# TensorE products without readers, ahead of and within the expert phase of an attention and mixture-of-experts kernel

**Trace summary.** How to read it: one execution, slowest core, us unless ns; L and a number is a source line. 1 busy time by engine, 2 the same in 40 slices (tenths; PEclk the granted TensorE clock), 3 DMA queues, 4 the chain that set the end, 5 groups by cost and what they waited for, 6 DMA issues and landing times. The chain is left out here.

```text
span 1687.0 us, 42231 instructions
## 1 busy us (share of the span) xinstructions
PE 1607.3 (95%) x12580; PEld 1278.5 (76%) x12581; DVE 1250.7 (74%) x5313; ACT 1008.1 (60%) x3110; POOL 286.5 (17%) x377
## 2 busy tenths in 40 slices
PE   5999999999999999999999999999999999994885
PEld 4778777888777877778788778777888787873664
DVE  5677878777777778777787777778777777774663
ACT  4666666566656656656565656566566656652663
POOL 1001111111111111111011011111110111112776
PEclk9999999999999999999999999999999999997998
DMA  7740000000000000000000000000000000002761
GB/s 213 223 140 26 25 26 20 26 26 20 26 19 26 20 26 25 20 26 26 21 24 23 23 20 26 25 26 20 26 26 20 26 19 20 13 14 87 211 181 40
DMA packets 69294, 77.67 MB, mean 46 GB/s; under 512 B 10983, under 2 KB 63373, under 8 KB 69265
## 3 DMA queue, kind: packets, MB, share of 16 engines
q1 hardware_dynamic: 61010, 60.17, 12.8%
q0 software_dynamic: 7680, 16.93, 2.8%
q10 hardware_dynamic: 576, 0.23, 0.0%
HBM read 47.61 MB, written 33.88 MB: 48 GB/s over the span
## 5 line engine op out<-in xcount | busy, mean ns | idle before, releaser
L674 ACT ACTIVATE Sm<-Sm,mneg 128x128 f32<-128x128 f32 (+1 forms) x1024 | 455.7, 448 | 373.6 <-DVE mneg L907 372.8
L907 DVE CUSTOM_DVE_ANT_0 Sm<-psS,MK 128x128 f32<-128x128 f32 (+1 forms) x1024 | 304.5, 354 | 123.8 <-PE psS L521 114.0
L548 PE MATMUL psO<-PT,V 128*64 128x256 f32 x2048 | 277.5, 392 | 2.4 <-ACT PT L667 2.0
L521 PE MATMUL psS<-KT,QT 64*128 64x128 f32 (+1 forms) x2048 | 238.5, 351 | 4.1 <-DVE mneg L907 2.6
L532 PEld LDWEIGHTS psT<-ident,Sm 128*128 128x128 f32 x1536 | 163.7, 141 | 98.7 <-issue 98.1
L532 PE MATMUL psT<-ident,Sm 128*128 128x128 f32 x1536 | 224.6, 283 | 0.0
L548 PEld LDWEIGHTS psO<-PT,V 128*64 128x64 f32 x2048 | 124.3, 136 | 123.9 <-issue 74.6
L667 ACT ACTIVATE PT<-psT 128x768 f32<-128x768 f32 x256 | 205.3, 802 | 6.7 <-PE psT L532 2.5
L674 ACT ACTIVATION_READ_ACCUMULATOR Sm<-Sm,mneg 128x1 f32 x1024 | 195.6, 191 | 0.0
L924 DVE TENSOR_TENSOR Sm<-Sm,rinv 128x512 f32<-128x512 f32 x256 | 192.8, 753 | 0.0
L396 POOL DMA_INDIRECT lists<-stg,lrow x64 | 76.6, 1197 | 623.3 <-DVE lrow L860 613.5
(11 more groups left out here) (155 smaller groups left out, 2958.2 us busy)
## 6 DMA issues: line engine op xcount, KB each, us to landing
lists<-pad SPq DMA_DIRECT2D x8, 1560.0 KB, 16.3
XS<-lists SPq DMA_DIRECT2D x48, 260.0 KB, 3.0
x_in<-in_x SPq DMA_DIRECT2D x32, 256.0 KB, 2.7
ctx_in<-in_ctx SPq DMA_DIRECT2D x32, 256.0 KB, 2.8
xr<-in_x SPq DMA_DIRECT2D x32, 256.0 KB, 2.7
W2R<-in_L_ffn_weights SPq DMA_DIRECT2D x1, 2048.0 KB
out<-Y,tok POOLq DMA_INDIRECT x96
W2R<-in_L_xattn_Wq SPq DMA_DIRECT2D x1, 1024.0 KB, 9.3
```

The source lines that it names most:

```text
L521: last = nc.tensor.matmul(psS[:, side, o:o + (it + 1) * P], QT[rows, p, it * P:(it + 1) * P], KT[rows, p, 0:(it + 1) * P], start=True, sto ...
L548: last = nc.tensor.matmul(psO[DH * side:DH * side + DH, 0:N], V[:, t, DH * h:DH * h + DH], PT[:, side, cols], start=(t == 0), stop=(t == 1))
L674: nc.scalar.activation(v, v, ACT.Exp, bias=mneg[:, p % 2, k:k + 1], scale=-1.0, accum_out=rsum[:, p % 2, k:k + 1]).then_inc(s_exp, 1)
L907: nc.vector.tensor_tensor_reduce(out=Sm[:, p % 4, side, cols], in0=psS[:, side, cols], in1=MK[:, cols], scale=-SCALE, scalar=3e38, op0=ALU ...
```

**Timings so far.**

| what | value |
| --- | --- |
| time, median of 3 | 1689.29 us (1687.95 to 1690.51) |
| the profiled execution | 1688.71 us, its span 1687.0 us |
| TensorE matmul busy over the span | 1607.3 us (95%) |
| TensorE busy in stretches of 10 us, 1570 to 1660 us | 81% to 94% |
| GpSimd busy in the same stretches | 76% to 78% |
| granted TensorE clock 1535 to 1548 us | 0.50 |
| granted TensorE clock 1551 to 1554 us, 1560 to 1660 us | 0.95, 1.00 |

**Task.**

```python
x = x + _L0_xattn_ref(_layernorm(x), ctx_1024, ctx_1024, Wq, Wk, Wv, Wo, bo, mask)   # 16 heads of 64
...
logits = x_flat @ router_w.T + router_b            # x_flat: _layernorm(x), 8192 tokens x 256
routed_idx = jnp.argmax(logits, axis=-1)           # 32 experts
def expert_mlp(w1, b1, w2, b2):                    # 256 -> 64 -> 256
    h = jax.nn.relu(x_flat @ w1 + b1)
    return jax.nn.relu(h @ w2 + b2)
...
x = x + y_all[routed_idx, jnp.arange(n)]
```

**Change tried.** TensorE gets products whose results nobody reads. Behind the last routing product of the first block come 42 of 512 columns in fp32r. In the second block, behind the transposition of the owner table, come 6 of 512 columns in float32. In `hid` comes one of 384 columns in float32, into columns of the PSUM bank that the hidden layer leaves free; the wait for that bank moves ahead of it.

```diff
@@ -626,6 +626,10 @@
             logits(B - 1, psR[1])
             ranks(B - 1)
 
+            for _ in range(42):
+                nc.tensor.matmul(psR[0][:, :], Woh[:, 0:1, 0:P].rearrange("p a d -> p (a d)"),
+                                 Wh["q"][:, 0:1, 0:512].rearrange("p a n -> p (a n)"), start=True, stop=True)
+
@@ -1183,6 +1187,9 @@
                 pe.wait_ge(s_own, B)
                 nc.tensor.transpose(psR[1][0:1, 0:P], owner[:], ident[:]).then_inc(s_te_pe, 1)
+                pe.wait_ge(s_w1r, 16)
+                for _ in range(6):
+                    nc.tensor.matmul(psR[0][:, :], ident[:], W1R[:, 0:4, 0:P], start=True, stop=True)
                 pe.wait_ge(s_row, 1)
@@ -1197,11 +1204,12 @@
                 def hid(i, u, free=True):
+                    if free:
+                        pe.wait_ge(s_h, U * i + u - 1)
+                    nc.tensor.matmul(psH[u % 2][:, P:4 * P], ident[:], W1R[:, 0:3, 0:P], start=True, stop=True)
                     pe.wait_ge(s_xht, U * i + u + 1)
                     for t in range(2):
                         pe.wait_ge(s_w1[t], U * i + u + 1)
-                    if free:
-                        pe.wait_ge(s_h, U * i + u - 1)
                     for c in range(KD):
```

**Estimate beforehand.** TensorE and GpSimd were taken as nearly level in the expert phase. 33 us added, less 10 recovered and 6.5 slack, gives 16 to 17; 1689.3 + 16.5 + 2 is about 1707 us, 8 in 10 between 1698 and 1718.

**After the run.** The edit cost 0.52% of the run time.

The changed kernel takes 1698.69 us (median of 8, 1696.07 to 1698.93) against 1689.20 us (8 runs of the kernel before beside it). The ratio is 1.0052, 95% interval 1.0041 to 1.0063: slower by some 9 us. The profiled executions, whose times are 1697.1 and 1688.7 us, lie 8.4 us apart. The prediction had the side right and the size wrong: 1707 us, with a range from 1698 to 1718 and a rise twice as large as the real one.

A forecast was written before the change was run, and what follows sets the result against it.

The forecast's parts named there:

- GpSimd set the end before: Expert phase: GpSimd's last write starts at 1677.86 us, TensorE's last output product at 1667.97, about 10 us earlier.
- the direct path: End of the expert phase: time from TensorE's last output product to GpSimd's last write, some 3.3 us.
- slack: Expert phase: what TensorE can lose before the end moves, 6 to 7 us over 48 pairs, taken as 6.5.
- the product's own time: Each pair of the expert phase: 384 float32 columns take about 0.70 us, 33 us over 47 pairs.
- how much idle time of TensorE the product takes up: Expert phase: of 33 us added, 10 us recovered from idle time, given 12.4 us of output products waiting for issue.
- The rival in the forecast: Expert loop: sequencer sets the pair's time, product hides entirely, 1688 us; held unlikely (0.03 same, 0.03 faster).
- the drains between groups: Expert loop, in the rival: gaps between TensorE's groups that, with idle time, hide the 0.7 us product entirely.
- the hand-over: Change of blocks before the expert phase: 42 fp32r and six float32 products, with the clock's gain +1 to +3 us.
- the clock gave back: First pairs of the expert phase: running at the full clock was worth 1 to 1.5 us.

**Why the side was right and the size wrong.**

**The main cause.** The product of 384 columns for each pair makes TensorE, which had been just faster than GpSimd, the slower of the two. TensorE's pair went from 2.465 us on average to a gapless 2.76 us, while GpSimd's two writes take 2.56 us, or 2.59 on average before. In the loop the two had been nearly level (2.54 us a pair on TensorE); over the last eight pairs TensorE took 2.10 us a pair, and there GpSimd fell behind. The last write moved by 8.3 us, and the median time rose from 1689.2 to 1698.7 us. With the same product cut to 256 columns the pair took 2.55 us and the time was 1688.3 us beside 1688.3 for the kernel before. With 128 columns it was 1689.4 beside 1688.9. Without the products ahead of the expert phase, but with this one, it stayed at 1698.6 us.

**Right: GpSimd set the end before, and its lead hides part of TensorE's loss.** The last write started 9.9 us behind the last output product, and the forecast took 3.3 us of that as the direct path and 6.5 us as slack. The last output product moved by 12.6 us and the last write by 8.3, so 4.3 us were hidden. Two things make it less than 6.5. The direct path is 4.0 us: the first write of a pair starts 2.7 us behind its output products and the second 1.28 us behind the first. And the last two pairs have less work on TensorE (intervals of 2.30 and 1.21 us against GpSimd's 2.56), so GpSimd falls 1.6 us behind again: its last write starts 5.55 us behind the last output product. In the kernels that write only one tile of each pair, where there is no such cover, the same change cost 18.0 us, from 1673.3 to 1691.3; 4.9 us of that come from the kernel before, whose output products were closer together there.

**Right: the product's own time.** It was forecast at 0.70 us and occupies 0.74 us between starts, in sum 34 us where the forecast had 33.

**Wrong: how much idle time of TensorE the product takes up.** The forecast counted 33 us of added work and 10 us of it recovered from idle time, since the output products showed 12.4 us of waiting for issue in 98 us. The mechanism it gave was right: the new product gives the array work while registers are loaded. There are 46 of these products between the first and the last output product, 46 x 0.74 = 34 us, and yet that stretch grew by only 11.9 us, from 115.9 to 127.7. So 22.2 us were recovered, and not 10. This is the step that failed: the term was less than half of what it should have been. With 22.2 in place of 10 and 4.3 in place of 6.5, the sum is 34.0 - 22.2 - 4.3 = 7.5 us, plus 0.8 for the later first product, or 8.3 us, which is what the last write moved. The forecast's own sum, 1689.3 + 16.5 + 2, is 1707.8 and was given as about 1707.

The starts show what the 22 us are. 18 us are the step from `hid` to the output products, 0.97 us on average before and 0.58 after. 4 us lie ahead of `hid`: before, it started 0.56 us behind `turn`, and now the product starts 0.47 us behind it. The rest is before the last pair.

Why the rows of waits showed too little: they covered 98 of the 116 us, and over the whole stretch they give 15 us. They also count idle time from the modelled end of the last matmul. The records of a `hid` last 0.66 us, but the next group can start 0.58 us behind its start, so that 0.08 us of each gap are shown as busy. And the 4 us ahead of `hid` are no wait in that view at all. The records of an output product show the same: each lasts 0.38 us, but the four of them hold the engine for 0.96 us, 0.24 us each. So a record's own duration here is not what it adds to a stream.

Where the idle time came from: for each pair TensorE's sequencer reads two expert numbers into registers between `hid` and the output products of the program. The sequencer's own records of one pair, before (output products from 1604.78 us, `hid` from 1603.78) and after (output products from 1657.78 us, the new product from 1656.46):

```profile
L1048 PEldq TENSOR_LOAD <-tile_row x2: 298/392/487, 1603.0 to 1603.9; - x2
L1048 PEldq SEQ_ASSERT  x2: 18/18/18, 1603.8 to 1604.5; - x2
...
L1052 PEldq TENSOR_LOAD <-tile_row x2: 298/302/306, 1655.3 to 1656.0; - x2
L1052 PEldq SEQ_ASSERT  x2: 18/18/18, 1655.8 to 1656.6; - x2
```

The two times are the starts of the first and of the last record. A read and its check took 0.6 to 1.0 us, and the last check comes 1.4 us behind the first read on average. Before, the output products start 0.3 us behind that last check (0.18 to 0.53 us in all 48 pairs), so the reads set when they start. After, they start 1.27 us behind it on average: the reads are over while the array is still at the product, and the step is 0.58 us in every pair. No run takes the reads away, so what the kernel would take without them isn't shown. The first read starts 0.74 us ahead of `hid` on the array before and 2.0 us after, so issued work now waits for the array and not the array for it. How much issued work can wait ahead of the array isn't shown.

With a product of 128 columns the step fell only in part, to 0.73 us on average and 0.59 us or less in half of the pairs; with 256 columns it is 0.59 us in nearly all of them.

**The rival in the forecast was half right.** It said that the sequencer and not the array sets the pair's time in the loop, so that the 0.7 us product would vanish entirely in idle time and in what it called the drains between groups, at 1688 us. It got a small chance, since the unrolled pairs were said to have almost no idle time. No run shows a drain by itself; between `turn` and `hid` the product took up 0.09 us a pair. The sequencer's reads did set when the output products started, and two thirds of the product did vanish. The unrolled pairs had idle time too: their step from `hid` to the output products was 0.90 us on average in the first block of unrolled pairs and 0.74 in the last, 1.04 in the loop, against 0.58 without a gap. With a product of two thirds of the width, 256 columns, the time stayed at 1688.3 us; TensorE's pairs grew from 2.465 to 2.515 us there, still within GpSimd's 2.56.

**Too high: the hand-over.** It was forecast at +1 to +3 us and cost nothing that the times show. The forecast's 0.12 us for 256 columns is the distance of starts: in the kernel before, groups of four such records start at 1520.00, 1520.47 and 1520.95 us. The 42 products took 11.2 us in 12.0 us of idle time and delayed nothing: the owner table was transposed at 1543.5 us as before. The 6 behind them took 5.3 us, and the first output product started 0.8 us later. With these 48 products alone the ratio to the kernel before was 1.0001 (0.9991 to 1.0010), and taking them out of the changed kernel left it at 1698.6 us. The clock did rise as forecast. The windows of the kernel before, and below them those of the changed one (stretch, its length, busy time and count of PE, PEld, DVE, ACT, POOL, then the granted clock as a share of full speed, DMA share, GB/s):

```profile
1530.00:1540.00 10.00, 0.31 (x5) 0.21 (x5) 4.69 (x32) 0.00 (x0) 2.04 (x2) 0.50 0.08 27
1545.00:1550.00 5.00, 2.34 (x12) 1.87 (x14) 4.56 (x17) 1.46 (x4) 0.00 (x0) 0.50 1.01 321
```

```profile
1530.00:1540.00 10.00, 8.87 (x37) 7.27 (x38) 4.64 (x32) 0.00 (x0) 2.04 (x2) 0.79 0.08 27
1545.00:1550.00 5.00, 5.00 (x20) 2.71 (x18) 4.96 (x19) 0.91 (x2) 0.00 (x0) 1.00 1.03 339
```

The first four records of the transpositions took 1.10 us at a granted clock of 0.50 (before) and 0.63 us at 1.00 (changed kernel). Before, the clock was back at 0.95 from 1551 us on without any help, and the transpositions of the expert phase had started at 1547.7 us. In the run with these 48 products alone, the stretch from the first transpositions to the first output product took 3.8 us in place of 4.5: the clock gave back 0.6 us, where the forecast had 1 to 1.5.

**What to carry to other kernels.**

Take an engine's idle time from the starts of its groups, set beside the shortest step that the same group takes anywhere, and not from the waits behind modelled ends: here the starts gave 22 us to fill where the rows of waits gave 12 to 15. Look at the sequencer's own records too: an engine that waits for nothing but issue may be waiting for register reads (0.30 us each here). When two engines run nearly level, compute what a pair costs on each: here added work was free up to the slower one's pace (2.56 us a pair, reached with 256 columns), and beyond it the excess counted. Before warming the clock, look how long the path really runs at the low clock: here it was from 1547.7 to 1551 us, and the products spent on it changed nothing in the time.

**What the runs showed of the hardware.**

Work without readers ahead of a group can close the gap in front of the next one. The same instructions lie between `hid` and the output products in all these kernels, and the step between them is 0.97 us on average without a product, 0.73 with one of 128 columns, 0.59 with 256 and 0.58 with 384. What the gap gives back is about what a narrow product takes: the output products are 2.465 us apart without one, and 2.44, 2.52 and 2.72 us with these three.

A read of one number from SBUF into a register of TensorE's sequencer took 0.30 us (medians of 96 from 0.300 to 0.305 us in the eight traces, at most 0.73). The two reads of a pair with their checks took 1.3 to 1.5 us in a row on average, and 384 columns more for the array ahead of them hid that: the step from `hid` to the output products stayed at 0.58 us.

With one indirect write from GpSimd for each pair in place of two, the 96 reads of the kernel before took 29.4 us in sum in place of 34.2, and its output products came 0.1 us closer together. In the changed kernel the reads took 29.5 us with two writes and 29.2 with one, and the output products stayed 2.76 us apart. Halving the writes also brought 3.9 us at the end: it comes 5.2 us behind the start of the last write in place of 9.1.

A float32 product with the identity held TensorE for 0.32, 0.53 and 0.74 us at 128, 256 and 384 columns, which is 0.21 us for each 128 columns and 0.11 us that doesn't depend on them. Of this, 0.09 us lay between `turn` and `hid` before (0.56 against 0.47 us), so that the full product added 0.65 us to the step from `turn` to `hid`.
